# Indices of the gathers loaded by SyncE, and the value weighing in four operations, in a graph-attention kernel

## What was changed

The copy of the indices on GpSimd goes away. SyncE loads the 16 index columns of the next batch by a DMA from the same resident table `srcV`, between its second and third query load of a batch, after all gathers of the batch before have landed; GpSimd waits for that load ahead of the first gather of each batch. The weighing of a quad, one VectorE operation over 4 tiles (1024 columns), becomes four operations over one tile (256 columns) each; the last one raises `v_used`.

```diff
+        idx_in = [sem(f"idx_in_{r}") for r in range(2)]
...
+                def next_indices(old, new):
+                    if old is not None:
+                        for i in range(QB):
+                            sp.wait_ge(kv_in[old.r][i], (old.use + 1) * (16 * J))
+                    sp.dma_start(idxb[:, new.r, :], srcV[:, ds(new.B * T, T)]).then_inc(idx_in[new.r], 16)
+
                 def body(quad, batch):
-                    an = batch(0)
+                    an, old, new = batch(0), batch(-1), batch(1)
                     if an is None:
+                        if new is not None:
+                            next_indices(None, new)
                         return
                     steps = [Step(quad(i), h) for i in range(QB) for h in range(2)]
                     for i, x in enumerate(steps):
+                        if i == 2 and new is not None:
+                            next_indices(old, new)
                         b = block_of(sp, x)
...
                         pool.wait_ge(s["v_used"], x.n + 1)
                         if i == 0:
-                            held(pool)
-                            pool.tensor_copy(idxb[:, an.r, :], srcV[:, ds(x.t, T)]).then_inc(s["idx_done"], 1)
-                            pool.wait_ge(s["idx_done"], an.g + 1)
+                            pool.wait_ge(idx_in[an.r], (an.use + 1) * 16)
                         held(pool)
...
                     dve.wait_ge(s["g_used"], x.n * 2 - 2 + 2 * RQ)
-                    dve.tensor_tensor(W[:, x.half, :, :, 0:HD], split(kv[:, x.r, x.tiles, D:2 * D]),
-                                      PP[:, x.r, x.tiles, :, 0].unsqueeze(3).to_broadcast([P, J, HEADS, HD]), ALU.mult
-                                      ).then_inc(s["v_used"], 1)
+                    for j in range(J):
+                        last = dve.tensor_tensor(W[:, x.half, j, :, 0:HD],
+                                                 kv[:, x.r, x.i * J + j, D:2 * D].rearrange("p (h d) -> p h d", h=HEADS),
+                                                 PP[:, x.r, x.i * J + j, :, 0].unsqueeze(2).to_broadcast([P, HEADS, HD]),
+                                                 ALU.mult)
+                    last.then_inc(s["v_used"], 1)
```

## The computation

```python
# per layer: N=6250 nodes, E=100000 edges, 8 heads of 32; edges sorted by dst
q, k, v = (x @ p['W' + c] + p['b' + c] for c in 'qkv')         # each split in 8 heads of 32
e = (edge_attr @ p['We']).reshape(-1, heads, d)
kj = k[src] + e
vj = v[src] + e
alpha = jnp.einsum('ehd,ehd->eh', q[dst], kj) / jnp.sqrt(d)
m = jax.ops.segment_max(alpha, dst, num_segments=n)
ex = jnp.exp(alpha - m[dst])
w = ex / (jax.ops.segment_sum(ex, dst, num_segments=n)[dst] + EPS)
out = jax.ops.segment_sum(w[:, :, None] * vj, dst, num_segments=n)
```

## Baseline

| | before |
|---|---|
| median time of 3 runs | 5731.09 us (5729.99 to 5733.08) |
| time of the profiled execution | 5733.96 us |
| span of the profiled execution | 5732.0 us |
| TensorE matmul busy | 4695.1 us (82%) |
| VectorE busy | 4035.9 us (70%) |
| ScalarE busy | 2555.1 us (45%) |
| GpSimd busy | 3213.7 us (56%) |
| chain that ended last, largest shares | GpSimd 39%, issue 26%, TensorE 16%, VectorE 13% |

### Its profile

One profiled execution on the slowest core, in us unless ns is written; L12 is line 12 of the kernel. 1 busy time (PEld: TensorE's weight loads), 2 busy tenths in 40 slices (PEclk: granted clock), 3 DMA queues, 4 the chain that ended last, 5 costly groups with the idle time before them and its releaser, 6 DMA issues.

```text
span 5732.0 us, 109329 instructions
## 1 busy us (share of the span) xinstructions
PE 4695.1 (82%) x21799; PEld 3488.3 (61%) x21800; DVE 4035.9 (70%) x7800; ACT 2555.1 (45%) x6983; POOL 3213.7 (56%) x3264
## 2 busy tenths in 40 slices
PE   5979999988879799988999788899899983229990
PEld 3467777777744677777777446777677762217660
DVE  4568888777878688788888787788787878800008
ACT  0155655555610565565555115555565653302210
POOL 2167777777711777777777117777777761140004
PEclk9999999999989899999999899999999995559995
DMA  5477777777733777777777338777777763321214
GB/s 156 146 227 231 231 230 228 230 227 229 227 115 133 233 229 229 229 232 231 230 228 218 116 131 244 229 228 232 229 229 229 231 201 110 113 92 60 90 50 132
DMA packets 555951, 1091.15 MB, mean 190 GB/s; under 512 B 92317, under 2 KB 353869, under 8 KB 555872
## 3 DMA queue, kind: packets, MB, share of 16 engines
q0 software_dynamic: 246976, 814.13, 47.3%
q1 hardware_dynamic: 301696, 269.65, 15.7%
q10 hardware_dynamic: 7200, 6.56, 0.3%
HBM read 969.02 MB, written 122.43 MB: 190 GB/s over the span
## 4 chain that ended last, share of the span: by engine, by line
POOL 39%; issue 26%; PE 16%; DVE 13%; DMA 3%; POOLq 1%; DVEq 1%; ACT 1%; SPq 0%; ACTq 0%
POOL s_ring L869 37%; PE psQ L1047 4%; PE psQ L608 4%; PE psT L622 2%; PE psA L622 2%; DMA s_ring<-kv_dram,s_idxb 2%; PE psA L1131 2%; PE psQ L1075 1%; DVE s_ring L1371 1%; DVE s_ring L1372 1%; DVE s_W L1334 1%; DVE s_zr L1335 1%; DVE s_W L1331 1%; DVE s_W L1330 1%; DVE s_W L1329 1%
## 5 line engine op out<-in xcount | busy, mean ns | idle before, releaser
L869 POOL DMA_INDIRECT s_ring<-kv_dram,s_idxb x2640 | 2872.6, 1088 | 902.4 <-issue 768.1
L1075 PE MATMUL psQ<-s_qring,s_OH 128*128 128x264 f32 x5280 | 1508.0, 412 | 163.0 <-DVE s_prod L1422 143.4
L1131 PE MATMUL psA<-s_W,s_G 128*128 128x272 f32 x5280 | 1509.7, 412 | 96.8 <-DVE psA L1506 92.2
L1416 DVE TENSOR_TENSOR s_prod<-psQ,s_ring 128x1024 f32<-128x1024 f32 x660 | 806.8, 1222 | 687.7 <-DMA s_ring<-kv_dram,s_idxb 490.0
L1075 PEld LDWEIGHTS psQ<-s_qring,s_OH 128*128 128x128 f32 x5280 | 963.2, 197 | 337.6 <-issue 189.7
L1131 PEld LDWEIGHTS psA<-s_W,s_G 128*128 128x128 f32 x5280 | 917.6, 194 | 243.8 <-issue 135.9
L916 ACT ACTIVATE s_G<-s_iota_r,s_ndl 128x128 f32<-128x128 f32 x2640 | 882.3, 392 | 12.9 <-PE psA L1055 10.7
L1431 DVE TENSOR_REDUCE s_alpha<-s_prod 128x32 f32<-128x1056 f32 x660 | 827.1, 1253 | 23.8 <-DVE s_prod L1422 0.3
L969 ACT ACTIVATE s_acc<-psA x1320 | 517.7, 392 | 726.2 <-PE psA L1118 703.6
L1495 DVE TENSOR_TENSOR s_W<-s_ring,s_PP 128x1024 f32<-128x1024 f32 x660 | 806.5, 1222 | 36.9 <-PE psA L1131 15.0
L931 ACT ACTIVATE s_OH<-psG 128x512 f32<-128x512 f32 x660 | 394.0, 597 | 611.1 <-PE psG L1064 609.5
(11 more groups left out here) (235 smaller groups left out, 4477.7 us busy)
## 6 DMA issues: line engine op xcount, KB each, us to landing
s_qring<-qx_dram SPq DMA_DIRECT2D x1320, 132.0 KB
s_ring<-kv_dram,s_idxb POOLq DMA_INDIRECT x2640
qx_dram<-s_ring POOLq DMA_DIRECT2D x75, 521.0 KB, 4.3
kv_dram<-s_ring POOLq DMA_DIRECT2D x75, 512.0 KB, 3.2
s_G<-qx_dram SPq DMA_DIRECT2D x75, 257.0 KB, 2.8
s_res<-res_dram SPq DMA_DIRECT2D x165, 64.5 KB
slots_dram<-s_prod POOLq DMA_DIRECT2D x16, 512.0 KB, 9.6
s_ring<-in_w SPq DMA_DIRECT2D x16, 512.0 KB, 4.6
```

Source lines behind the costliest of these rows:

```text
L869: pool.indirect_dma_start(kv[:, an.r, t, :], None, kv_dram, bass.IndirectOffsetOnAxis(ap=idxb[:, an.r, t:t + 1], axis=0)).then_inc(kv_in[a ...
L1075: last = pe.matmul(psQ[:, j, 0:QW], OH[:, j, :], qring[:, 2 * x.i + h, :], start=True, stop=True)
L1131: last = pe.matmul(here, G[:, q.r, q.i * J + j, :], W[:, q.half, j, :, :].rearrange("p h w -> p (h w)"), start=False, stop=True, skip_grou ...
L1416: dve.tensor_tensor(prod[:, :, :, 0:HD], split(psQ[:, :, 0:D]), split(kv[:, x.r, x.tiles, 0:D]), ALU.mult).then_inc(s["k_used"], 1)
```

## A guess before measuring

GpSimd's gathers were taken to set the pace in the edge stages. From 5731 us, minus 119 for the index copy and 245 for gather excess, plus 150 given back, came about 5520 us, range 5430 to 5640.

## On the chip

Run time went down by 5.1%.

The changed kernel takes 5442.32 us (median of 4 runs, 5436.40 to 5445.94); the kernel before, in the runs beside it, 5732.09 us. The ratio is 0.9491 with a 95% interval of 0.9474 to 0.9507: 290 us faster. The profiled execution has a span of 5433.0 us.

The account below looks back on a forecast made before the run.

Parts of the forecast that it names:

- gather and weighing exclude each other: Edge stages: a gather starting just after the weighing takes 1.88 us against 0.95 clear, ending 0.82 us after the weighing.
- The gathers set the pace before: Edge stages: GpSimd's 2,640 gathers, 1.088 us each, set the pace; VectorE idles 688 us before the score product.
- Two thirds of the gathers' excess go, 245 us: Gathers' excess of 0.138 us each, 364 us in all; slipping between quarter operations removes about two thirds, 245 us.
- The copy of the indices costs 119 us on the path: GpSimd's index copy lengthens its chain by 0.72 us a batch, about 119 us over 165 batches.
- Four operations cost VectorE 0.4 us a quad: Weighing: four operations of 256 columns cost 0.4 us more than one, some 260 us of VectorE over 660 quads.
- TensorE and VectorE soon become the limit; with the division's own cost, 150 us are given back: Edge stage: weighing delays TensorE, busy 92 of 100 us and soon the limit; this plus VectorE's added cost gives back 150 us.
- Slower, about 5800 us, if no gather slips in between the operations: Four weighing operations follow too closely; each gather waits 1.6 us, not 1.2, excess nearly doubles; about 5800 us, slower 0.09.

## Afterwards

### Why the prediction was right

The main cause of the 290 us is the division of the weighing. Alone it made the kernel 288 us faster (ratio 0.9498), as much as the whole change (0.9491); with SyncE's index load alone the gain was 142 us. It works by way of GpSimd: gathers that start while VectorE weighs wait for the operation in progress to end. The forecast had it that gather and weighing exclude each other, which is so only for the start of a gather: one already under way runs on, at 0.95 us. Between 2000 and 2900 us the longest gather took 1.98 us with one operation of 1.22 us, 1.48 with two of 0.69 us, and 1.20 with four of 0.42 us, against 0.95 for a clear one; the mean of all 2,640 went from 1,088 to 967 ns. The gain ends at 290 us because VectorE and TensorE then set the pace.

- *The gathers set the pace before.* Right. GpSimd took 23.2 us for 16 gathers and a copy, the 23.2 us of a batch. With a quarter of the gathers left out, the weighing undivided and SyncE loading the indices, the kernel took 5346 us, 249 us less than with the index load alone, and a batch took 20.9 us.
- *Two thirds of the gathers' excess go, 245 us.* Right in kind, mis-sized. The mean fell by 121 ns of the 138 above a clear gather, 88%, which over 2,640 gathers is 319 us of GpSimd's time. As many gathers as before begin during the weighing (600 against 577), but on average they lose 74 ns in place of 636. A held gather ends 0.82 us after the operation, so it loses the rest of that operation less 0.13 us, and of a short piece little is left.
- *The copy of the indices costs 119 us on the path.* Right where GpSimd paces (142 us with this part alone, the gathers' mean being 11 ns shorter as well). On top of the division it brought nothing that the runs can tell: 5450 us without it and 5442 with it. Once the gathers have stopped pacing, the index load has next to nothing left to give.
- *Four operations cost VectorE 0.4 us a quad.* Mis-sized. Operations that follow each other overlap, and four take 1.43 us against 1.22 for one, 0.2 us more. With a quarter of the gathers left out, where GpSimd doesn't pace, four operations instead of one cost 73 us.
- *TensorE and VectorE soon become the limit; with the division's own cost, 150 us are given back.* The mechanism is right: in a stretch of an edge stage a batch takes 21.38 us, and 21.37 us with a quarter of the gathers gone, so there even that brings nothing. The size is in part luck. The gathers' 319 us and the forecast 119 us of the copy sum to 438 us, 290 came, and 148 us are left over; but that is a remainder, and no run measured it. The one part that was measured, in the kernel with a quarter of the gathers left out, is the division's cost of 73 us. That the rest is gain for which there was no room is argued.
- *Slower, about 5800 us, if no gather slips in between the operations.* It didn't happen: of the gathers that began during the weighing the longest took 1.23 us. Nor does the 5800 us follow from its own terms, by which the excess of 364 us nearly doubles: 5731 - 119 + 364 would be 5976 us.

The forecast of 5520 us lay 78 us too high. On paper that is the 74 us by which the fall of the gathers' excess was undersized, with 150 us given back against 148. But the terms don't add up one by one. With two operations a quad the mean gather fell by only 81 ns, 214 us over all, less than the 245 of the forecast, and the kernel took the same 5441 us: there GpSimd still paces, at 21.3 us a batch, where with four operations VectorE and TensorE pace at 21.4. So the time of the changed kernel follows from this next limit more than from how far the gathers' excess fell.

The Trainium skill's page "SBUF — State Buffer", section "Who interferes with whom", says that a VectorE instruction with two SBUF inputs contends with a GpSimd instruction that reads SBUF, and that one with at most one SBUF input, outside VectorE's 2-port modes, doesn't. The traces agree: the weighing (two SBUF inputs) held gathers up, by up to 1.03 us between 2000 and 2900 us; the score product and the reduction (one SBUF input each) left them at 0.95 us. The same section reports that a tensor-tensor operation was not seen to stall DMA; for these gathers, which take their offsets from an SBUF tile, the measurement decides, and they were held up. That it is the reading of the offsets that has to wait was not tried.

### What to carry to other kernels

Where GpSimd's indirect DMAs set the pace, look for gathers longer than the common one and at which VectorE operation runs when they start; a long operation with both inputs in SBUF can be cut into pieces. The wait shrinks faster than the piece: the mean gather lay 138 ns above a clear one with one operation, 57 with two and 17 with four. Cut no finer than needed: two pieces gave the same time as four here, and cutting costs VectorE time (1.22, 1.29 and 1.43 us a quad with one, two and four), which counts as soon as VectorE paces. Before adding two remedies for one limit, work out where the next limit lies, here only 8% below in the period of a batch (21.4 us against 23.2); one of them alone may take up all the room, as the division did.

### What the runs showed of the hardware

- A gather is held up at its start only. In the changed kernel one that had begun 0.08 us before the four weighing operations took 0.95 us, as though they weren't there. In the kernel with a quarter of the gathers left out and an undivided weighing of 1.22 us, 209 gathers were under way when a weighing began, and the longest took 0.953 us.
- A short scan of 0.48 us (line 1482 in the changed kernel), with two inputs in SBUF as well, holds gathers too: of 132 that began during it 48 took over 1.00 us, the longest 1.14. Of the 25 that began during the scan ahead of it (line 1480), which takes one input from PSUM, none took over 0.95 us.
- After a wait GpSimd is slow to start. In the changed kernel, gathers that had waited for the weighing to free a quad of the ring began 0.83 to 0.97 us after its end, where gathers that wait for nothing follow each other after 0.30 us. The 0.82 us between the index copy and the first gather in the kernel before look like the same thing; that wasn't tried.
